# Linear attention with a 5x5 convolution: three small elementwise operations of the last stage move from VectorE to GpSimd

### What does this kernel compute?

```python
qkv = einsum('bchw,oc->bohw', x, w_qkv)              # 1x1 convolution, 768 channels
dw  = depthwise_conv5x5(qkv, w_dw)
agg = grouped_1x1(dw, w_pw)                          # groups of 8 channels
t   = concat([qkv, agg], 1).reshape(B, 64, 24, H * W)  # 64 heads of q, k, v, 8 channels each
q, k, v = relu(t[:, :, :8]), relu(t[:, :, 8:16]), t[:, :, 16:]
v   = concat([v, ones], 2)
vk  = einsum('bhen,bhdn->bhed', v, k)
o   = einsum('bhed,bhdn->bhen', vk, q)
o   = o[:, :, :-1] / (o[:, :, -1:] + 1e-15)          # numerator over denominator
y   = einsum('bchw,oc->bohw', o.reshape(B, 512, H, W), w_proj)
out = x + batchnorm(y)
```

### What does the change do?

`rec_lo` (the low part of the inverse denominators) and `diagonals` (the two diagonal matrices `vk_diag` and `sden` of the next batch) leave VectorE's program and enter GpSimd's: `rec_lo` behind the second of the four `norm_lo` tiles in even chunks, `diagonals` behind the four tiles of chunk 0's turn. The bodies of the operations stay the same. At the start of the stage GpSimd makes those of the first batch, before its first `norm_lo`.

```diff
             @block.gpsimd
             def _(pool):
-                def norm_lo(b, c):
-                    for t in range(T):
-
-                        pool.wait_ge(s_nh, (b * CHUNKS + c) * T + t + 1)
-                        nc.gpsimd.tensor_tensor(nl[c % 2][:, t], qraw(c)[:, t], nh[c % 2][:, t].bitcast(F32),
-                                                ALU.subtract).then_inc(s_nl, 1)
+                def norm_lo(b, c, t):
+
+                    pool.wait_ge(s_nh, (b * CHUNKS + c) * T + t + 1)
+                    nc.gpsimd.tensor_tensor(nl[c % 2][:, t], qraw(c)[:, t], nh[c % 2][:, t].bitcast(F32),
+                                            ALU.subtract).then_inc(s_nl, 1)
+
+                def diagonals(b, par):
...
+                    nc.gpsimd.tensor_tensor(
...
+                        ALU.mult).then_inc(s_dg, 1)
+                    nc.gpsimd.tensor_tensor(
...
+                        ALU.mult).then_inc(s_sd, 1)
+
+                def rec_lo(b, J):
+                    pool.wait_ge(s_rh, b * PAIRS + J + 1)
+                    nc.gpsimd.tensor_tensor(rec_l[:], den[:], rec_h[:].bitcast(F32), ALU.subtract).then_inc(s_rl, 1)
 
                 def body(b, last, par):
                     for c in range(CHUNKS):
-                        if at := follow(b, c, last):
-                            norm_lo(*at)
-
-                norm_lo(0, 0)
+                        at = follow(b, c, last)
+                        for t in range(T):
+                            if at:
+                                norm_lo(*at, t)
+                            if c % 2 == 0 and t == 1:
+
+                                if at_pair := pair_ahead(b, c - 1, last):
+                                    rec_lo(*at_pair)
+                        if c == 0 and not last:
+                            diagonals(b + 1, 1 - par)
+
+                pool.sem_inc(s_rl, 1)
+                pool.wait_ge(s_z, 2)
+                pool.wait_ge(s_er, 1)
+                diagonals(0, 0)
+                rec_lo(0, 0)
+                for t in range(T):
+                    norm_lo(0, 0, t)
                 by_batch(pool, body)
...
             @block.vector
...
                         for t in range(T):
                             if at:
                                 product(*at, t)
-                            if c % 2 == 0 and t == 1:
-
-                                if at_pair := pair_ahead(b, c - 1, last):
-                                    rec_lo(*at_pair)
                         if not last:
-                            if c == 0:
-                                diagonals(b + 1, 1 - par)
                             if c == 1:
                                 vk_lo(b + 1)
```

More of the change, by code:

```diff
@@ new lines, in diagonals @@
+                def diagonals(b, par):
+                    v = keep["vk"][:, bass.ds(b, 1)]
+                    heads = keep["headmask"][:]
+                    nc.gpsimd.tensor_tensor(
+                        vkd[:].rearrange("p t (h e) -> p t h e", e=DIM),
+                        v[:, :, :, 0:DIM].rearrange("p b t (h e) -> p (b t) h e", h=1).broadcast_to([P, T, HT, DIM]),
+                        heads.rearrange("p (t h e) -> p t h e", t=1, e=1).broadcast_to([P, T, HT, DIM]),
+                        ALU.mult).then_inc(s_dg, 1)
+                    nc.gpsimd.tensor_tensor(
+                        sden[par][:, :, HT:2 * HT],
+                        v[:, :, :, DIM:].rearrange("p b t h -> p (b t) h").broadcast_to([P, T, HT]),
+                        heads.rearrange("p (t h) -> p t h", t=1).broadcast_to([P, T, HT]),
+                        ALU.mult).then_inc(s_sd, 1)
@@ L1184, in take_sums @@
                     nc.vector.tensor_reduce(keep["vk"][:, b, KT:T, :], vk_m[:, b % 2], AX_X, ALU.add).then_inc(s_er, 1)
[L1186 to L1199, removed]
                 def vk_lo(b):
@@ L1214, in invert @@
                     nc.vector.reciprocal(den[:], den[:]).then_inc(s_rc, 1)
-                def rec_lo(b, J):
-                    dve.wait_ge(s_rh, b * PAIRS + J + 1)
-                    nc.vector.tensor_tensor(rec_l[:], den[:], rec_h[:].bitcast(F32), ALU.subtract).then_inc(s_rl, 1)
                 def product(b, c, t):
@@ L1255, in body @@
                             add_x(b, c, kt, par)
-                dve.sem_inc(s_rl, 1)
                 dve.sem_inc(s_f, KT)
@@ L1260, in _ @@
                     nc.vector.memset(sden[par][:], 0.0).then_inc(s_z, 1)
[L1261 to L1265, removed]
+                for b in range(4):
                     take_sums(b)
@@ L1272, in _ @@
                 invert(0, 0)
-                rec_lo(0, 0)
                 for b in range(8, n_batch):
```

### What did one profiled run look like?

How to read it: one execution, slowest core, us unless ns; L and a number is a source line. 1 busy time by engine, 2 the same in 40 slices (tenths; PEclk the granted TensorE clock), 3 DMA queues, 4 the chain that set the end, 5 groups by cost and what they waited for, 6 DMA issues and landing times. The chain is left out here.

```text
span 5424.3 us, 92334 instructions
## 1 busy us (share of the span) xinstructions
PE 5196.6 (96%) x27988; PEld 4225.6 (78%) x27988; DVE 3296.3 (61%) x5653; ACT 2863.4 (53%) x4486; POOL 2455.3 (45%) x1832
## 2 busy tenths in 40 slices
PE   6999999999998999999999999999999989999998
PEld 5888888788887888888888888888888866666666
DVE  5544445445454555655655655655655578888887
ACT  4544544544553555555555555555555544454554
POOL 2211311311221555555555555555555546666666
PEclk9999999999999999999999999999999999999999
DMA  5555454554544444444444444444444357767765
GB/s 213 222 228 215 205 233 195 219 233 199 217 188 178 127 129 132 123 133 134 120 133 135 119 137 131 122 135 134 120 139 127 118 208 273 271 255 277 268 255 194
DMA packets 390193, 975.19 MB, mean 180 GB/s; under 512 B 20289, under 2 KB 283297, under 8 KB 361377
## 3 DMA queue, kind: packets, MB, share of 16 engines
q1 hardware_dynamic: 318720, 905.93, 46.9%
q10 hardware_dynamic: 71424, 68.66, 3.7%
HBM read 542.94 MB, written 431.58 MB: 180 GB/s over the span
## 5 line engine op out<-in xcount | busy, mean ns | idle before, releaser
L723 POOL TENSOR_TENSOR grid_lo<-grid_in,grid_hi 128x544 fp32r<-128x544 f32 x768 | 1219.5, 1591 | 1141.7 <-ACT grid_hi L837 1141.5
L916 PE MATMUL ps_conv<-grid_hi,band_hi 128*128 128x512 f32 x3072 | 1256.0, 409 | 39.4 <-POOL grid_lo L723 39.4
L916 PE MATMUL ps_conv<-grid_hi,band_lo 128*128 128x512 f32 x3072 | 1213.4, 395 | 0.0
L916 PE MATMUL ps_conv<-grid_lo,band_hi 128*128 128x512 f32 x3072 | 1212.5, 395 | 0.0
L423 POOL TENSOR_TENSOR xl<-xraw,xh 128x1024 fp32r<-128x1024 f32 x120 | 346.8, 2941 | 1220.4 <-ACT xh L374 1220.4
L837 ACT ACTIVATE grid_hi<-grid_in 128x1088 fp32r<-128x1088 f32 x768 | 855.7, 1114 | 60.8 <-issue 51.6
L752 DVE TENSOR_TENSOR grid_lo<-grid_in,grid_hi 128x544 fp32r<-128x544 f32 x768 | 590.9, 769 | 459.0 <-ACT grid_hi L837 440.1
L916 PEld LDWEIGHTS ps_conv<-grid_hi,band_hi 128*128 128x128 f32 x3072 | 577.6, 188 | 163.6 <-issue 31.6
L531 PE MATMUL ps_qkv<-xh,wq_hi 128*128 128x512 f32 x1536 | 615.3, 401 | 82.6 <-ACT stage_v L389 59.5
L916 PEld LDWEIGHTS ps_conv<-grid_lo,band_hi 128*128 128x128 f32 x3072 | 577.2, 188 | 138.4
L916 PEld LDWEIGHTS ps_conv<-grid_hi,band_lo 128*128 128x128 f32 x3072 | 579.9, 189 | 112.2
(11 more groups left out here) (123 smaller groups left out, 9450.7 us busy)
## 6 DMA issues: line engine op xcount, KB each, us to landing
grid_in<-grid SPq DMA_DIRECT2D x384, 578.0 KB, 4.0
q_raw<-relu_q SPq DMA_DIRECT2D x80, 1024.0 KB, 9.5
grid<-stage_q SPq DMA_DIRECT2D x32, 2312.0 KB, 6.9
grid<-stage_k SPq DMA_DIRECT2D x32, 2312.0 KB, 6.9
grid<-stage_v SPq DMA_DIRECT2D x32, 2312.0 KB, 7.1
xraw<-in_x SPq DMA_DIRECT2D x32, 2048.0 KB, 10.9
relu_q<-qbuf SPq DMA_DIRECT2D x32, 2048.0 KB, 11.1
relu_q<-q_agg ACTq DMA_DIRECT2D x256, 256.0 KB, 2.3
```

What stands on the lines that cost most here:

```text
L723: nc.gpsimd.tensor_tensor(gl[s % RING][:, 0], columns(s, 0), gh[s % RING][:, 0].bitcast(F32), ALU.subtract).then_inc(s_gl, 1)
L916: last = nc.tensor.matmul(ps_c[s % RING][:], w, mv, start=(k == 0), stop=(k == 11))
```

### What were the times without the change?

| | before |
|---|---|
| median of 3 runs | 5441.15 us (5432.11 to 5442.78) |
| the profiled execution: its own time | 5426.38 us |
| its span | 5424.3 us |
| busy TensorE matmul / VectorE / ScalarE / GpSimd | 96% / 61% / 53% / 45% |

### Did it help?

The kernel now needs 1.4% more time.

| | before | after |
|---|---|---|
| median | 5438.42 us (5432.11 to 5442.78, 4 runs) | 5516.28 us (5513.38 to 5520.53, 4 runs) |
| the profiled execution: its own time | 5426.38 us | 5515.81 us |
| its span | 5424.3 us | 5513.7 us |

The ratio is 1.0141 with a 95% interval of 1.0126 to 1.0156: the kernel became slower, by 77.9 us between the medians.

What follows compares the result with a forecast made beforehand. The prediction took TensorE, running projections back to back, to bound the last stage. Its terms, +96 us at the transposes, +13 us for rec_lo and -29 us of x_y waits, summed to +80 us: 5520 us, range 5480 to 5555.

Steps and rivals of the forecast that it cites:

- TensorE stands 6.4 us at the transposes, 96 us in 15 batches: Last stage, transposes after chunk 0's projection: TensorE waits about 6.4 us for GpSimd's vk_diag, +96 us over 15 batches.
- Behind the stand all goes on as before: Last stage, TensorE's work after the wait at the transposes: not stated in the prediction, which gave it no term.
- `rec_lo`, late behind two low parts, costs 13 us: Last stage, spreads that need rec_lo: it ends 0.3 to 0.5 us late, twice a batch, some +13 us.
- A lighter VectorE gives back 29 of the 40 us that TensorE waits for VectorE's addition into x_y: Last stage, TensorE's waits for x_y: VectorE, about 6 us lighter per batch, returns most of them, -29 us.
- The forecast's other side: Last stage: low parts and diagonal precede chunk 0's projection end, x_y waits fall away, about 5410 us; chance of faster 0.07.

### Why was the prediction right: a stand at the transposes, and two sizes that made up for each other?

The kernel became slower because TensorE, which bounds the last stage, now has to wait for GpSimd once in each batch; this is the cause that was forecast. GpSimd makes the next batch's diagonal (`vk_diag`) only behind four low parts and one `rec_lo`, while TensorE asks for it right behind the projection of chunk 0. TensorE stands about 4.9 us in each batch, 72.1 us in all, and then runs its next matmuls at the lower clock, which costs 29 us more. With the diagonals put back on VectorE and `rec_lo` left on GpSimd the ratio to the kernel before was 1.0002 (0.9987 to 1.0018); with both on GpSimd but the diagonals ahead of the low parts it was 0.9996 (0.9983 to 1.0008); as the change has it, 1.0141.

The time came out at 5516 us against a forecast of 5520. That it came so near is luck: the stand was put 24 us too large, and the lower clock behind it, 29 us, was left out.

- *TensorE stands 6.4 us at the transposes, 96 us in 15 batches.* The mechanism was right and the size too large: 4.93 us in the batch shown. The four low parts with `rec_lo` and the diagonal took GpSimd 7.28 us (4825.48 to 4832.76), where the sum had 6.8 + 1.8 = 8.6. The diagonal took 1.10 us and not 1.8: the estimate was VectorE's time for it, which was itself drawn out by a GpSimd operation beside it (below). The other 0.6 us is the tiles, which ran at 1.25 to 1.28 us where the sum had 1.3 to 1.37; of the four that it was taken from, one had been drawn out to 1.74 us beside that same VectorE operation.
- *Behind the stand all goes on as before.* This was not said but taken for granted, and it is the step that failed. The granted clock was 0.53 in the 6 us from just before the stand's end, and the matmuls from there to the next projection took 5.35 us in place of 3.05. When the stand was filled with 20 matmuls whose result is not used, the clock stayed at 1.00, these matmuls took 3.11 us, and the last stage lost 28.9 us of its length. The Trainium skill, "TensorE: Matmul & The Clock Gate", section "What's actually happening", says that the array's clock is set by how busy it has been of late, at 1.2 or 2.4 GHz; the filled and the empty stand agree with it.
- *`rec_lo`, late behind two low parts, costs 13 us.* The waits for it sum to 9.6 us. It costs more than that indirectly, since it stands ahead of the diagonal: with `rec_lo` back on VectorE the stand was 3.70 us and the last stage 16.4 us shorter.
- *A lighter VectorE gives back 29 of the 40 us that TensorE waits for VectorE's addition into x_y.* It gave 23.3 (40.4 to 17.1).

By the measured terms the sum is 72.1 + 28.9 + 9.6 - 23.3 = 87.3 us, against 88.4 us by which the last stage grew between the two profiles. The medians differ by 77.9 us only. The profiled execution of the kernel before was the fast end of its runs (5426 us where four timed ones took 5432 to 5443), and the earlier stages, which the change doesn't touch, ended between 4373 and 4397 us in six profiled executions; the remaining 10 us were not traced further.

The forecast's other side, that the diagonal might come in time and the kernel then gain 30 us, did not come even where it could: with the diagonals early on GpSimd the waits for x_y fell to 18.0 us, but the waits for `rec_lo` rose to 25.0. Once the long stand is gone, nothing hides a `rec_lo` that ends 1.07 us late in chunk 0's turn.

### What carries over to other kernels?

When work moves to an idle engine, read the engine's program order and the consumer's, not the busy shares: GpSimd had 4.71 us free just ahead of the low parts, and the change put the diagonal behind them and `rec_lo`, 6.2 us of work; with the diagonal made in the free time the ratio was 0.9996. A wait of the bounding engine can cost more than its length: here 72 us of standing brought 29 us of lower clock with it. And an estimate for the new engine should come from its own rows, not from the old engine's time, which may hold a disturbance that goes away with the move.

### What did the runs show of the hardware that was not expected?

VectorE's `vk_diag` took 1.77 us in the loop of the kernel before, but 0.70 us with the diagonals put back on VectorE and `rec_lo` alone on GpSimd. Rows of the kernel before, and then of that other kernel:

```profile
4858.57 1.30 DVE L1195 TENSOR_TENSOR sden<-vk,headmask 128x64 f32<-128x64 f32 x1
...
4858.05 1.74 POOL L1091 TENSOR_TENSOR q_norm_lo<-q_raw,q_norm_hi 128x512 fp32r<-128x512 f32 x1
```

```profile
4810.76 0.70 DVE L1202 TENSOR_TENSOR vk_diag<-vk,headmask 128x512 f32<-128x512 f32 x1
4811.36 1.34 DVE L1207 TENSOR_TENSOR sden<-vk,headmask 128x64 f32<-128x64 f32 x1
...
4811.27 2.59 POOL L1090 TENSOR_TENSOR q_norm_lo<-q_raw,q_norm_hi 128x512 fp32r<-128x512 f32 x2 [4.74 <-ACT q_norm_hi L1132]
```

In the kernel before `vk_diag` began at 4856.87, 0.07 us behind the first of four GpSimd subtractions at 4856.80. In the other kernel it ran from 4810.76 to 4811.46 with GpSimd idle until 4811.27, and there the small `sden`, 64 columns, which began 0.09 us behind GpSimd, took 1.34 us; its shortest instance took 0.21. So a VectorE operation that reads two tensors from SBUF took about 1.1 us longer when a GpSimd operation had just begun, near the length of one such operation (1.28 us). It goes the other way too: the second subtraction in the kernel before began at 4858.05, while `vk_diag` ran until 4858.65, and took 1.74 us, where the first took 1.30. `product`, which reads one of its inputs from PSUM, stayed at 0.69 us throughout. The Trainium skill, "SBUF — State Buffer", section "Who interferes with whom", says that a VectorE instruction with two SBUF inputs contends with a GpSimd instruction that reads SBUF, and that the order of issue decides which of the two is held up; these rows agree. Read so, of the 3.07 us that the diagonals took VectorE in each batch before, about 2.2 us (1.77 - 0.70 and 1.30 - 0.21) were not work but waiting for GpSimd.

On GpSimd the diagonal, a product of two broadcast operands into float32, took 1.10 us for 512 columns, and the subtraction of two plain tensors into fp32r 1.28 us; which of these differences, if not the multiplication in place of the subtraction, makes it faster was not tried.
